# A gated Toeplitz layer: three sets of PSUM banks, networks in one bank, another opening order, other places for the runs and a split last evacuation

### What does this kernel compute?

```python
xn = x / (norm(x, axis=-1) * 96 ** -0.5 + 1e-8)
u = silu(xn @ u_w.T + u_b)                 # 288 channels
v = silu(xn @ v_w.T + v_b)
# two small networks of 3 hidden layers of 256 give, for each channel, one value per
# distance -63..63; each is the Toeplitz matrix of a convolution along one axis
out = conv(v, rows of the image, network 2) + conv(v, columns of the image, network 1)
return (u * out) @ o_w.T + o_b + x
```

### Which lines change?

- The pairs of the first stage take three sets of two banks in turn instead of two; half 1 keeps two. The networks' matmuls all use bank 7, their sums are taken for one column instead of 128, and the last layer's two results are made one after the other.
- In the opening the first two steps are loaded and normalised together instead of the first alone; the networks' first squares and sums come ahead of that; GpSimd takes the weights' low parts and all squares of chunk 1, VectorE the squares of chunk 0; TensorE's warming transposes are 12, 34 and 8 instead of 30, and the transposes of steps 1 and 2 stand between the pairs of the step before.
- The third stage tile of half 0 is moved to another place, so that it is loaded in the last chunk, and the load of the first norms of half 1 stands two units later.
- The last unit's crossed copies are made by VectorE, beside ScalarE's straight one. VectorE's low part of half 1's first step stands behind them. In the second half the first two transposes of the gated tile wait only for the first part of the gate.

```diff
-        stage = [place(f"stage{k}", [P, 2, H, UNIT], V + U_BYTES * k) for k in range(STAGES)]
+        stage_place = [place(f"stage{k}", [P, 2, H, UNIT], V + U_BYTES * k) for k in range(CH)]
+        STAGE_PLACES = ((0, 1, 3), (0, 1, 2))
+        stage = [[stage_place[k] for k in places] for places in STAGE_PLACES]
...
+        A_SETS, R_BANK = 3, 7
+        def pair_banks(half, t, pair):
+            return 2 * ((PAIRS * t + pair) % A_SETS if half == 0 else pair % 2)
...
-        WARM = 30
+        FIRST = 2
+        WARM = (12, 34, 8)
...
         def conv_through(engine, half, unit):
-            engine.wait_ge(conv_out, Y_PARTS * (UNITS * half + unit + 1))
+            before = half * (Y_PARTS * (UNITS - 1) + 1)
+            if unit < UNITS - 1:
+                engine.wait_ge(conv_out, before + Y_PARTS * (unit + 1))
+            else:
+                engine.wait_ge(conv_out, before + Y_PARTS * unit + 1)
+                engine.wait_ge(conv_crossed, 2 * (half + 1))
...
# SyncE, the opening and the loads of the runs
+            sp.dma_start(r_pw[:, 0], pos_w).then_inc(pos_loaded, 16)
+            sp.dma_start(r_pw[:, 1], pos_b).then_inc(pos_loaded, 16)
-            for first, steps, loaded in ((0, 1, x_first_loaded), (1, CH - 1, x_all_loaded)):
+            for first, steps, loaded in ((0, FIRST, x_first_loaded), (FIRST, CH - FIRST, x_all_loaded)):
...
                         sp.wait_ge(a_stored, 32 * A_PARTS)
-                        for n in range(2):
+                        for n in range(STAGES):
                             load_stage(0, n)
...
-                if half == 0:
-                    sp.wait_ge(ua_stored[0], 16 * (STEPS // 2))
-                    load_stage(0, 2)
-                    sp.wait_ge(ua_stored[1], 16 * (STEPS // 2))
-                    load_norms(0)
                 for n in range(STAGES, UNITS):
                     load_stage(half, n)
-                    if half == 0 and n % 4 == 2 and 0 < n // 4 < CHUNKS:
+                    if half == 0 and n == STAGES + 1:
+                        for k in range(2):
+                            sp.wait_ge(ua_stored[k], 16 * (STEPS // 2))
+                        load_u(0, 2, 2)
+                        load_norms(0)
+                    if half == 0 and n % 4 == 3 and 0 < n // 4 < CHUNKS:
                         load_norms(n // 4)
...
# GpSimd, the opening
-            scale_a0(0, 0, 0)
-            for r in range(1, CH - 1):
-                square_a0(0, r)
-            for r in range(CH - 2):
-                square_a0(1, r)
+            for t, (n, w) in enumerate(((0, wv), (1, wu))):
+                scale_a0(t, 0, t)
+                split_low(n, w)
+            for r in range(CH):
+                square_a0(1, r)
...
# ScalarE, the first stage and the last unit
-                    start = first and r == 0
-                    if not start and not (last and r == CH - 1):
+                    opening = first and r < FIRST
+                    if not opening and not (last and r == CH - 1):
                         high_x(t + 1, r + 1)
                     for pair in range(2):
                         silu_v(0, t, pair)
+                    if opening:
+                        high_x(t + 1, r + 1)
...
-                    for i in range(2):
+                    for i in range(2 if n < UNITS - 1 else 0):
...
# VectorE, the opening (from its start, after the rows of xh and xl) and the end of a convolution
             dve.wait_ge(pos_loaded, 2 * 16)
             dve.wait_ge(positions, 2)
             for n in range(2):
                 for c in range(RC):
                     last = nc.vector.tensor_scalar(r_h[:, n, c], r_pos[:], r_pw[:, 0, n, c:c + 1],
                                                    r_pw[:, 1, n, c:c + 1], ALU.mult, ALU.add)
             link(last)
+            rpe_square()
+            dve.wait_ge(x_first_loaded, 32)
+            squares_of(0, FIRST)
+            run(norms(0, FIRST, 0))
+            dve.wait_ge(x_all_loaded, 32)
+            squares_of(FIRST, CH - FIRST)
+            low_x(0, 0)
+            opening = norms(FIRST, CH - FIRST, 1, 0)
+            run(opening[:9])
+            low_x(1, 1)
+            run(opening[9:])
...
                 if half == 0:
                     set_x_rows(0)
+                dve.wait_ge(conv_done, UNITS * (half + 1))
+                n = UNITS - 1
+                for i in range(2):
+                    to, of = slice(H * i, H * i + H), slice(H - H * i, P - H * i)
+                    nc.vector.tensor_copy(v[to, UNIT // 2 * n + UNIT // 4:UNIT // 2 * (n + 1)],
+                                          ps[of, SET_BANK[n % 2] + 1].rearrange("p (c e m) -> p c m e", e=2, m=P)
+                                          ).then_inc(conv_crossed, 1)
+                if half == 0:
                     low_x(STEPS, 0)
...
# TensorE
-                        for c in range(RC):
-                            last = nc.tensor.matmul(ps[:, 7, n * P:(n + 1) * P], r_sq[:, n, c], r_ones[:],
+                    for c in range(RC):
+                        last = nc.tensor.matmul(ps[:, R_BANK, n * P:n * P + 1], r_sq[:, n, c], r_ones[:, 0:1],
...
-                wait(pe, silu_done, PAIRS * xs + (pair - 1))
+                wait(pe, silu_done, PAIRS * xs + pair + 1 - (A_SETS if half == 0 else 2))
+                bank = pair_banks(half, xs, pair)
...
             pe.wait_ge(consts_ready, 3)
-            for _ in range(WARM):
-                nc.tensor.transpose(ps[:, O_BANK, 0:P], ident[:], ident[:])
+            warm(WARM[0])
+            pe.wait_ge(zeroed, 2)
+            rpe_sums(0)
+            warm(WARM[1])
             transpose_x(0, 0)
+            warm(WARM[2])
...
+                    for pair in range(PAIRS):
+                        if first and r == 0 and pair == 2:
+                            pe.wait_ge(w_lows, 2)
+                        project(0, t, r, pair)
+                        if opening and pair == 1:
+                            transpose_x(t + 1, r + 1)
...
# body1, half 1 out
-                    if first and r == 0:
-                        conv_through(pe, 1, UNITS - 1)
+                    if start:
+                        conv_through(pe, 1, UNITS - 2)
                     for k in range(NCH):
-                        transpose_g(1, t, r, k, NCH * (r % 2) + k, ...)
+                        if start and k == 2:
+                            conv_through(pe, 1, UNITS - 1)
+                        transpose_g(1, t, r, k, NCH * (r % 2) + k, ..., start and k < 2)
```

More of the change, by code:

```diff
@@ L330, in load_stage @@
                 for i in range(2):
-                    sp.dma_start(stage[k][H * i:H * i + H].rearrange("p a k c -> p a (k c)"), runs
+                    sp.dma_start(stage[half][k][H * i:H * i + H].rearrange("p a k c -> p a (k c)"), runs
                                  ).then_inc(stage_loaded[k], 16)
@@ L454, in scale_a0 @@
             def scale_a0(t, c, r):
-                pool.wait_ge(norms_ready, c + 2 if t else 1)
+                pool.wait_ge(norms_ready, 1 if isinstance(t, int) and t < FIRST else c + 2)
                 wait(pool, x_transposed, t - 1)
@@ L467, in square_a0 @@
             def square_a0(c, r):
-                if r == 0 or c == 0:
+                if r == 0:
                     pool.wait_ge(x_all_loaded, 32 * (c + 1))
@@ L485, in phase_a @@
                 for r in range(CH):
-                    if not (first and r == 0):
+                    if not (first and r < FIRST):
                         scale_a0(CH * c + r, c, r)
-                    if first and r == 1:
-                        square_a0(1, CH - 2)
-                        square_a0(1, CH - 1)
                     if c < CHUNKS - 2:
@@ L559, in silu, with projection @@
                 nc.scalar.activation(target, source, ACT.Silu).then_inc(silu_done, 1)
-            def projection(pair):
-                return ps[:, 2 * (pair % 2):2 * (pair % 2) + 2, 0:D]
+            def projection(half, t, pair):
+                bank = pair_banks(half, t, pair)
+                return ps[:, bank:bank + 2, 0:D]
             def silu_v(half, t, pair):
@@ L597, in phase_a @@
                         silu_v(0, t, pair)
+                    if opening:
+                        high_x(t + 1, r + 1)
                     for pair in range(2):
[L599 to L602, removed]
+                        silu_u(0, t, pair, u_tile(0, r), ua_stored[r % 2], 16 * (2 * c + r // 2))
+            for c in range(CHUNKS):
+                phase_a(c, c == 0, c == CHUNKS - 1)
             def phase_c(half):
@@ L772, in low_x, with squares_of @@
                                         op=ALU.subtract).then_inc(xl_ready, 1)
[L774 to L800, removed]
+            def squares_of(first, steps):
+                tiles = slice(NB * first, NB * (first + steps))
+                link(nc.vector.tensor_tensor(out=x_sq[:, tiles], in0=x_chunk(0)[:, tiles], in1=x_chunk(0)[:, tiles],
```

(82 more changed lines are left out.)

119 lines of the change are left out of this document (55 added, 64 removed).

### What did one profiled run look like?

How to read it: one execution, slowest core, us unless ns; L and a number is a source line. 1 busy time by engine, 2 the same in 40 slices (tenths; PEclk the granted TensorE clock), 3 DMA queues, 4 the chain that set the end, 5 groups by cost and what they waited for, 6 DMA issues and landing times.

```text
span 787.4 us, 19301 instructions
## 1 busy us (share of the span) xinstructions
PE 751.0 (95%) x7178; PEld 678.7 (86%) x7178; DVE 473.4 (60%) x858; ACT 534.5 (68%) x868; POOL 280.6 (36%) x187
## 2 busy tenths in 40 slices
PE   6699999998999999899999999998999999899997
PEld 5599989997999999799999999997999999787785
DVE  7566645336788898444444444444555544488887
ACT  3366667765666676677777777774766676676674
POOL 4333333211311122455555555511000000398885
PEclk8799999999999999999999999999999999999999
DMA  8655555479888976588888988859555555499996
GB/s 196 153 162 161 161 164 159 154 203 212 177 194 181 197 169 162 156 259 268 272 272 267 271 272 265 269 189 203 142 133 135 135 136 135 161 281 316 322 325 197
DMA packets 132306, 161.12 MB, mean 205 GB/s; under 512 B 69772, under 2 KB 97420, under 8 KB 132236
## 3 DMA queue, kind: packets, MB, share of 16 engines
q1 hardware_dynamic: 132236, 160.15, 73.3%
HBM read 109.49 MB, written 50.63 MB: 203 GB/s over the span
## 4 chain that ended last, share of the span: by engine, by line
PE 83%; DMA 6%; DVE 5%; issue 2%; ACT 2%; POOL 1%; SPq 1%; ACTq 0%; DVEq 0%; POOLq 0%
PE ps L1004 25%; PE ps L1093 16%; PE ps L1065 10%; PE ps L1078 9%; PE ps L1014 8%; PE ps L1024 8%; PE ps L995 3%; DMA x_e<-in_x_eT 3%; DMA stage<-a_dram 2%; PE ps L1027 1%; DVE g L906 1%; DVE x_e L915 1%; POOL u_in L515 1%; DMA u_in<-u_dram 1%; PE ps L978 1%
## 5 line engine op out<-in xcount | busy, mean ns | idle before, releaser
L515 POOL TENSOR_TENSOR u_in<-u_in,v 128x1152 f32<-128x1152 f32 (+2 forms) x66 | 174.7, 2655 | 156.0 <-DMA u_in<-u_dram 138.5
L906 DVE TENSOR_TENSOR g<-ps,g 128x512 fp32r<-128x512 f32 (+1 forms) x192 | 125.4, 679 | 50.2 <-ACT g L582 41.4
L862 DVE COPY toepB<-stage 64x512 f32<-64x512 f32 x144 | 105.4, 732 | 79.2 <-PE ps L1093 69.5
L1093 PE MATMUL ps<-toepB,vt 128*128 128x128 f32 x1152 | 141.3, 276 | 0.0
L1093 PEld LDWEIGHTS ps<-toepB,vt 128*128 128x128 f32 x1152 | 136.0, 194 | 0.2 <-issue 0.2
L1004 PE MATMUL ps<-wu,xh 97*128 97x288 f32 x512 | 124.7, 309 | 2.2
L1004 PE MATMUL ps<-wv,xh 97*128 97x288 f32 x512 | 120.6, 311 | 4.7 <-DVE xl L771 3.7
L771 DVE TENSOR_TENSOR xl<-ps,xh 96x512 fp32r<-96x512 f32 x64 | 43.9, 686 | 127.9 <-ACT xh L555 127.8
L559 ACT ACTIVATE v<-ps 128x576 f32 (+1 forms) x128 | 83.5, 652 | 43.4 <-PE ps L1004 33.1
L1014 PE MATMUL ps<-ident,u_in 128*128 128x128 f32 (+1 forms) x768 | 101.3, 275 | 5.0 <-POOL u_in L515 4.5
L1024 PE MATMUL ps<-g,wo 128*96 128x512 f32 x384 | 101.9, 400 | 0.0
(11 more groups left out here) (83 smaller groups left out, 1021.2 us busy)
## 6 DMA issues: line engine op xcount, KB each, us to landing
stage<-a_dram SPq DMA_DIRECT2D x144, 256.0 KB, 4.3
u_in<-u_dram SPq DMA_DIRECT2D x64, 576.0 KB, 5.5
u_dram<-u_out SPq DMA_DIRECT2D x48, 576.0 KB, 3.3
x_e<-in_x_eT SPq DMA_DIRECT2D x64, 192.0 KB, 4.3
out<-x_e SPq DMA_DIRECT2D x64, 192.0 KB, 4.1
u_dram<-u_in SPq DMA_DIRECT2D x16, 576.0 KB, 3.1
x_n<-in_x SPq DMA_DIRECT2D x16, 384.0 KB, 5.9
xa<-in_x SPq DMA_DIRECT2D x64, 96.0 KB, 4.6
```

Source lines behind the costliest of these rows:

```text
L515: return nc.gpsimd.tensor_tensor(out=tile, in0=tile, in1=v[:, start // 2:end // 2, bass.ds(t * NB, NB)].rearrange("p c n e -> p n c e"), o ...
L862: nc.vector.tensor_copy(toepB[n % 2][rows, :, rows], stage[n % STAGES][rows, axis].rearrange("p k c -> p c k")[:, :, ::-1]).then_inc(toepB ...
L906: nc.vector.tensor_tensor(out=low, in0=ps[0:w, bank], in1=high.bitcast(f32), op=ALU.subtract).then_inc(gl_ready, 1)
L1093: last = nc.tensor.matmul(ps[:, SET_BANK[n % 2] + c // NB, (c % NB) * P:(c % NB + 1) * P], vt[n % 2][:, c], toepB[n % 2][:, c], start=Fals ...
```

### How fast was the old version?

| | us |
|---|---|
| median of three runs | 787.2 (786.3 to 788.52) |
| profiled execution | 789.24 |
| span in the profile | 787.4 |
| TensorE busy | 751.0 (95%) |
| ScalarE busy | 534.5 (68%) |
| VectorE busy | 473.4 (60%) |
| GpSimd busy | 280.6 (36%) |
| mean granted TensorE clock | 0.983 of full |

### What was predicted before the run?

TensorE was taken to bound the first stage, so late matmul starts count. The gains 8.5 (opening) + 6 (third set) + 1 (sums) + 3 (convolution start) + 1.5 (ends) = 20 us took 787.2 to 767 us, range 760 to 778.

### What happened to the run time?

The kernel now needs 1.4% less time.

The changed kernel takes 775.57 us (median of four, 774.17 to 776.51) where the kernel before, timed with it, takes 786.75: a ratio of 0.9857, 95% interval 0.9826 to 0.9888, or 11.2 us (8.8 to 13.7). That is faster, as forecast, and inside the stated range of 760 to 778, but 8.6 us above the forecast of 767. A later timing on another chip gave 777.34 us, ratio 0.9893 (0.9868 to 0.9918). The profiled execution took 774.17 us, with a span of 772.4.

A forecast was written before the change was run, and what follows sets the result against it.

The forecast's parts named there:

- Opening: Start of the first stage: first projection at 15 us, fourth step's some 8 to 10 us earlier than 42.32; counted 8.5 us.
- Third set: Settled first-stage steps: a third set of banks removes the wait for the first SiLU's banks, 0.20 us in some 30 steps: 6.
- Sums by one column: Networks in the first stage: sums taken by one column instead of 128, an estimate of 1 us.
- Start of the convolution: Matmuls' Toeplitz wait of 7.0 us, 3.3 of it from late stage loads: 2.5 us gained, and 0.5 of clock.
- Ends of the convolutions: Gate's wait of 4.5 us: split copies and two early transposes gain 2, less 0.5 for the later low part.
- The rival: Longer VectorE chain delays first projection 3 us, low clock stays, ScalarE limits settled steps, third set gives nothing: 790 us; slower 0.03.

### Why the prediction had the right side and nearly twice the gain

The kernel became faster by 11.2 us (775.57 after 786.75) because the opening of the first stage lost its stalls and the third set of banks shortened the settled steps: with the old opening put back alone it took 784.7 us, with two sets put back alone 783.0. The forecast was 20 us, 767. What is missing was lost where the change put new waits into TensorE's path. The two profiles lie 15.0 us apart, and held against the forecast the stretches fell short by 3.9 us at the ends of the two convolutions, 2.4 at the start of the first, and 1.9 in the first stage behind its opening, against 1.2 more than forecast in the opening and 1.7 behind the second convolution. The other 3.8 us lie between those profiles and the medians, and are not put down to a stretch. Steps count from 0. Point by point:

- **Opening, forecast 8.5 us: right in size, with a part that had no price.** The first projection was to start at 15 us and did at 14.97, later than the 13.55 of before; step 3's started at 32.91 instead of 42.32. One part of what went was VectorE's in-order waiting: before, TensorE waited 3.7 us ahead of the transposes at 30.4 us for a low part that stood in VectorE's program behind norms, which themselves waited for the networks' sums on TensorE. The other part was the clock, which the prediction mentions and does not price. Windows of TensorE's opening, two of the kernel before, then two of the changed one (length, busy time of PE, PEld, DVE, ACT and POOL, granted clock, DMA share, GB/s):

```profile
13.00:19.00 6.00, 5.45 (x23) 5.48 (x24) 5.55 (x19) 1.96 (x3) 2.72 (x4) 0.50 1.19 292
31.00:40.00 9.00, 6.86 (x30) 6.43 (x29) 3.76 (x10) 2.54 (x4) 1.61 (x2) 0.51 0.16 62
...
13.00:19.00 6.00, 5.21 (x41) 4.77 (x39) 4.62 (x10) 4.43 (x7) 4.77 (x7) 1.00 1.20 292
22.00:25.00 3.00, 3.00 (x14) 2.97 (x15) 2.93 (x6) 1.68 (x3) 0.45 (x1) 0.50 0.89 158
```

  From the first projection to the transposes for step 5 it took 32.3 us and then 21.2. Of these 11.1 us, 5.5 are waits (7.5 and then 2.0 us) and about 1 is the networks' first sums, which now come earlier; the other 4.6, by this estimate, are matmuls that ran at the low level of the clock before and at the full one after. Whether the new order or the new warming transposes kept the clock up, no run separates. Nor is it kept up each time: the transposes for step 5, at 45.9 us before, came at 36.1 to 39.4 us in the profiles with the new opening, a gain of 6.5 to 9.8 us, later where the clock had fallen more. Moving one of GpSimd's squares behind the scaling of step 3, for which TensorE waits, changed nothing (776.6 us).

- **Third set, forecast 6 us over some 30 steps: mechanism right, number of steps wrong.** A settled step fell from 3.93 to 3.61 us, a gain of 0.3, more than the 0.2 of the sum, which counted the wait between the second and third pair alone; the matmul behind it also took 0.24 us to the next one, and now 0.13. But it paid in half of the steps only: the last 15 steps, all but one or two without networks, gained 4.5 us (62.55 to 58.08), the 8 steps before them, with networks, 0.8 (39.18 to 38.34). There TensorE arrived earlier and waited for the networks' norms: 4.0 us in three waits for r_diag, the tile in which VectorE hands these norms over, where it had waited 0.6. With the matmuls that read r_diag (the spreads) moved behind the second pair of their step, the waits were gone, those 8 steps took 35.35 us, and the kernel 771.4. The failed step is the assumption that a shorter step is worth the same wherever TensorE is busy.

- **Sums by one column, forecast 1 us: mis-sized.** Eight such instructions took 0.95 to 1.00 us, with 128 columns 1.05 (at full clock): 0.1 to 0.3 us in the three layers behind the opening. In both kernels the weight loads of the eight keep that path busy for 1.0 us, and they did not change.

- **Start of the convolution, forecast 3 us: wrong, 0.6.** The stalls for late runs did go, but others came. The third stage tile is now loaded in the last chunk, in front of the store that frees u_out, the tile into which ScalarE writes u; ScalarE waited 3.4 us for that store, TensorE 2.3 us for ScalarE, and a stretch at low clock followed. The changed kernel's timeline:

```profile
156.18 1.19 ACT L574 ACTIVATE u_out<-ps 128x576 f32<-128x576 f32 x2 [3.44 <-DMA u_dram<-u_out]
156.88 1.14 PE L1122 MATMUL ps<-v,toepA 64*64 64x128 f32 x32 [2.30 <-ACT u_out L574]
```

  Its windows there (length, busy time of PE, PEld, DVE, ACT, POOL, granted clock, DMA share, GB/s):

```profile
156.00:162.00 6.00, 4.81 (x50) 4.57 (x51) 1.46 (x3) 3.11 (x4) 1.30 (x2) 0.72 0.76 193
162.00:168.00 6.00, 6.00 (x98) 5.40 (x96) 3.82 (x7) 3.79 (x6) 0.48 (x1) 1.00 0.84 183
```

  Moving that load back behind the store alone did not help (777.0 us): the units then waited 1.6 and 1.5 us for their runs. The DMA engines' share lies between 0.76 and 1.12 in the windows from 146 to 186 us, and the change had also brought a 576 KB load of u into the stretch. With that load moved to unit 20 the stretch from the last step to unit 8 took 42.7 us instead of 45.4, and the kernel 773.4 us. Some of this difference between two profiles could be the clock, which fell in the one and not in the other; but in the three profiles with the load in its early place and the clock full the stretch took 44.7 to 45.9 us. The failed step was to price an order of transfers by the wait it removes, in a stretch where the DMA engines are nearly full.

- **Ends of the convolutions, forecast 1.5 us of gain: wrong sign.** Beside the gain the prediction counted 0.5 us for the low part that now stands behind VectorE's crossed copies; it costs 2.4 us of TensorE's time at the end of half 0, since the first projection waits for it and not for the copies. That end, from the last unit's columns to the first output, took 12.0 us before and 13.3 to 17.1 in the changed kernel, depending on whether the low clock followed the wait; 11.6 with the low part put first (773.3 us), 12.0 with the old evacuation (773.5 us beside 777.3). These two kernels are equally fast, so the split evacuation itself is not shown to gain. At the end of half 1 the evacuation takes 1.4 us instead of 1.8, but TensorE now waits twice, 1.3 and 1.9 us, where it waited once, 2.5, and the first output came 1.1 us later in the profile. The clock fell in both: before, it began to fall inside the wait, after, behind both waits, over the matmuls that lead to the output (windows, one of the kernel before, then two of the changed kernel, columns as above):

```profile
685.00:688.50 3.50, 3.10 (x15) 2.69 (x16) 1.20 (x2) 1.44 (x3) 3.50 (x3) 0.51 0.12 41
...
669.00:673.00 4.00, 1.22 (x10) 0.70 (x8) 3.65 (x7) 2.50 (x5) 2.67 (x2) 1.00 0.58 153
673.00:678.00 5.00, 4.53 (x19) 3.62 (x20) 2.52 (x4) 2.32 (x4) 5.00 (x3) 0.66 0.46 146
```

  In four other runs with the same code at that end the clock stayed full and it took 10.6 us; in the six others it fell and it took 12.0 to 12.2. The early transposes are not needed for the fall, since it stands in the kernel before, and again with the old ends put back (11.6 us).

- **The rival** (longer VectorE chain, low clock, ScalarE as the limit) had its first part right in kind, 1.4 us of delay instead of 3; ScalarE was no limit, as the step of 3.61 us shows.

The four placements can be mended without giving up the change: with the networks' spreads behind the second pair, the low part before the copies, the load of u at unit 20 and the third stage load behind the last store the kernel takes 766.3 us, ratio to before 0.9748. The first three, with an edit that alone changed nothing in place of the fourth, gave 0.9747, so the fourth is not shown to add to them.

### What carries over to other kernels?

Count a shorter step only in the steps where no other chain ends last: ask at each place who will be waited for once the engine in front is early. An operation moved to another engine also delays what stands behind it in that engine's program, so list the consumers of both. A transfer moved ahead of another while the DMA engines are nearly full is a trade; look for one that can leave the stretch. Before two profiles of one stretch are compared, compare the granted clock in it.

### What did the runs show of the hardware?

- After a stop of 2 to 3 us TensorE's granted clock fell to its lower level (1.2 of 2.4 GHz) for several microseconds in some executions and not in others of the same program: after the same wait of 2.4 to 2.5 us one profile stayed at 1.00 and another showed 0.67, 0.50 and 0.55 in the three windows of 4 us at and behind it, which made one end 13.3 or 17.1 us long. Over all runs that end has this wait in eight profiles, and the clock fell in five of them; in the five profiles without it the longest stop there was 1.2 us, and the clock stayed full. The Trainium skill, "TensorE: Matmul & The Clock Gate", Part 1 (on the clock gate), says that a gate on the clock follows how busy the array has recently been; the traces agree in that the falls stand at or behind the stops. Why one stop brings a fall and an equal one does not, no run shows.
- A VectorE operation on 128x18 values with two inputs takes 0.18 us alone and 0.75 us under a GpSimd multiplication, which lengthens the networks' norms; the reciprocals between them, with one input, took 0.27 us either way (timeline after):

```profile
41.47 1.61 POOL L476 TENSOR_TENSOR x_sq<-free_rows 128x384 f32<-128x384 f32 x2
...
41.58 0.75 DVE L703 SCALAR_TENSOR_TENSOR n_tmp<-n_tmp 128x18 f32<-128x18 f32 x1
42.36 0.27 DVE L701 RECIPROCAL n_tmp<-n_tmp 128x18 f32<-128x18 f32 x1
...
43.28 0.18 DVE L703 SCALAR_TENSOR_TENSOR n_tmp<-n_tmp 128x18 f32<-128x18 f32 x1
43.50 0.27 DVE L701 RECIPROCAL n_tmp<-n_tmp 128x18 f32<-128x18 f32 x1
```

  The Trainium skill, "SBUF — State Buffer", section "Who interferes with whom", says that the two engines share a pair of ports that one of them locks for a whole instruction; these rows agree.
